# A four-layer graph and expert kernel: another order inside the column of the tridiagonalisation, later waits for mixing matrices and expert weights, and another order of the rows of shares

## The chip, the cores and the metric

The kernel runs on one core of one Trainium2 chip. The metric is the device time of one execution in microseconds (us). A core has TensorE (PE, its weight loads PEld), VectorE (DVE), ScalarE (ACT), GpSimd (POOL) and SyncE (SP), each with its own in-order queue; they wait for each other through semaphores. Here SP issues all plain DMAs, and POOL the indirect ones.

## The reference

The input `x` has 128 batches of 64 nodes of 128 features (8,192 tokens). Four layers are added to it one after the other, each on the layer norm of the sum so far:

```python
x = x + _L0_gnn_ref(_layernorm(x), adj, ...)   # two graph convolutions with adj, then four small LSTMs
x = x + _L0_ffn_ref(_layernorm(x), ...)        # 32 experts, the best one for each token
x = x + _L1_gnn_ref(_layernorm(x), adj, ...)   # mixes nodes with the eigenvectors of a Laplacian
x = x + _L1_ffn_ref(_layernorm(x), ...)        # 8 experts, the best two, weighted by a softmax
```

Three things in it matter here. The third layer needs all eigenvectors `U` of a symmetric 64x64 matrix made from `adj`: `_, U = eigh(L_norm)`, then `U (relu(U^T x W1 + b1) W2 + b2)` over the nodes. The fourth layer sends each token to two experts and adds the two weighted answers ("shares") to the token. Nothing else is computed from the eigenvectors.

## The kernel before, in words

The program is written out by engine: a block each for SP, POOL, DVE, ACT and PE, with counted semaphores between them. In order of time:

- **Tridiagonalisation, beside the first graph layer.** DVE runs 62 columns of a Householder reduction of the 64x64 matrix (lines 770 to 795, `for i in range(NODES - 2)`). All 128 partitions are in use: `QB` holds the accumulated reflections in its lower 64 partitions and the matrix in its upper 64 (`LOW`, `UP`). A column begins when PE has multiplied the vector `YQ` with `QB` (line 1568) into bank 0 of PSUM. DVE copies that row to `ROW` (773), takes the sign of its second element (774), copies one column of `QB`'s upper half to `YB` (775), sums the squares of the tail (776), adds the head's square (779), and asks ACT for a square root (1341). Then it refines the root (554, 555), forms the reflection's head (782), its norm (784), a dot product for every row of `QB` (785), a reciprocal and factors (788 to 793), the next `YQ` (794) and the new `QB` (795), which asks PE for the next product. `ch(...)` is a helper that raises a semaphore with an instruction and lets DVE wait for it before the next one; an instruction without it is followed by the next at once; `ch.made` raises it and `ch.wait` waits later. After every row PE, ACT and DVE do pieces of the graph layer that are placed by column number: sixteen tiles of 512 tokens, a new one every 3.5 columns; `gnn_beside_row` and `gnn_beside_root` hold DVE's pieces, `gnn_after_row` PE's, four 128x128 products each (written as two passes each). The tables of `tiles_at` put one such group of four after a row, except that every seventh column (2, 9, 16, ... 51, eight of them) has two groups, the first product of a tile (1539) and a mix (1530) that waits for DVE's piece `y1s`.
- **LSTMs, then 32 experts.** PE is the busiest engine. DVE computes eigenvalues and then eigenvectors beside them. They end with a copy into `UU` (1152), which raises `mixes_ready` to 1; SP then loads `UU` by four DMAs into the block matrices `MIX_U` and `MIX_UT` (375), which raises it to 65.
- **Second graph layer, beside the routing of the fourth.** Groups of two tiles: means (1748), centring, first weights, `MIX_U` product, second weights, `MIX_UT` product (1733, 1779). DVE writes the normalised rows with the token's number (`token_id`) into `XROW`, and finds each row's place; POOL scatters the rows to `slots` in HBM (516, 128 DMAs) by expert. DVE writes a table of 39 tiles with their expert and first slot (`TAB`, 1239).
- **Eight experts.** 39 tiles of 512 slots. For each SP reads the table with `value_load` into a register and loads the rows (386), the first weights `W1T` (395), a side table `BT` (400) and the second weights `W2T` (406), in two or more buffers each. PE turns the rows (1723), ACT and DVE split them in two parts (1475, 1276), PE makes the two layers of three products each (1786 to 1788). POOL scatters the shares to `shares_out` in HBM (523), whose row is the token's number plus 8,192 for the second choice.
- **End.** When all shares have landed, SP loads them in pairs of tiles (414), 16 DMAs of 512 KB; DVE adds the two shares (1329) and adds them to `X` (1331); SP stores `X` to `out` (423), 8 DMAs of 512 KB. Four pairs of loads go ahead; the load of pair n+4 stands in SP's queue behind the store of pair n.

The order of the work around the change is thus written by hand: SP's queue, POOL's queue, and the column numbers of the graph pieces. PE waits for `mixes_ready >= 65` before the first mean of the second graph layer, and SP waits for the table, for the weights written earlier, and for all 128 scatters (`sent`) before it loads anything for the eight experts. In `XROW` and `X`, block b of a tile holds the tokens 128 b + p on partition p, and `token_id` says so.

Of the kernel before, what the change touches and what calls it, by code (L numbers as in the profile page):

```python
# [13 lines left out]
F32 = mybir.dt.float32  # L14
# [7 lines left out]
P = 128  # L22
# [23 lines left out]
ROW_F = D + 4  # L46
TOKEN, CHOICE, GAP = D, D + 1, D + 2
# [35 lines left out]
def build(nc, xT, xrows, adj, adjT, wg, bg0, bg1, wihT, whhT, bih, bhh, rwT, rb, f0w1, f0b1, f0w2, f0b2,  # L83
          g1w, g1b1, g1b2, wgate, bgate, f1w1, f1w2, f1b, out):
    with ExitStack() as ctx:
        def sb(name, shape, dt=F32):
            return ctx.enter_context(nc.sbuf_tensor(name, shape, dt))
# [143 lines left out]
        SCRATCH = sb("SCRATCH", [P, 15 * 3 * NODES])  # L231
        XB = SCRATCH[:, 0:HALF * SHIFTS].rearrange("p (i k) -> p i k", k=SHIFTS)
# [97 lines left out]
        def _(sp):  # L330
# [48 lines left out]
            sp.wait_ge(S["f1", "side"], 16)  # L379
            sp.wait_ge(S["f1", "sent"], 16 * 2 * TOK // P)  # L380
# [10 lines left out]
            for k in range(TILES1):  # L391
                e = sp.value_load(TAB[0:1, 1, k:k + 1], min_val=0, max_val=E1 - 1)
                if k >= 2:
                    sp.wait_ge(S["f1", "hid"], C1 * (k - 1))
                sp.dma_start(W1T[:, k % 2, :, :].bitcast(F32), wsplit[0, bass.ds(e, 1), :, :, :].rearrange("e p a h -> (e p) a h"))\
                  .then_inc(S["f1", f"w1{k % 2}"], 16)
                if k >= 4:
                    sp.wait_ge(S["f1", "yf"], k - 3)
                    sp.wait_ge(S["f1", "idx"], k - 3)
                sp.dma_start(BT[:, k % 4, :], bsplit[bass.ds(e, 1), :, :].rearrange("e p k -> (e p) k"))\  # L400
                  .then_inc(S["f1", f"bt{k % 4}"], 16)
                if k + 2 < TILES1:
                    load_rows(k + 2)
                if k >= 2:
                    sp.wait_ge(S["f1", "used"], C1 * (k - 1))
                sp.dma_start(W2T[:, k % 2, :, :].bitcast(F32), wsplit[1, bass.ds(e, 1), :, :, :].rearrange("e p a h -> (e p) a h"))\
                  .then_inc(S["f1", f"w2{k % 2}"], 16)
# [4 lines left out]
            def load_pair(n):  # L412
                for c in range(2):
                    sp.dma_start(YIN[:, n % 4, c, :].rearrange("p (b d) -> p b d", d=D),
                                 rows_of(shares_out, c * TOK + n * 2 * TILE)).then_inc(S["f1", f"yin{n % 4}"], 16)
# [15 lines left out]
        def _(pool):  # L431
# [22 lines left out]
            g.iota(token_id[:, :], [[P, TOK // P]], base=0, channel_multiplier=1, allow_small_or_imprecise_dtypes=True)  # L454
# [73 lines left out]
        def _(dve):  # L528
# [18 lines left out]
            def root_twice(ins, x, out, tmp, step=None):  # L547
# [3 lines left out]
                if step is not None:  # L551
                    gnn_beside_root(step)
# [51 lines left out]
            def both(k):  # L604
                return sc[:, k:k + 1]
# [164 lines left out]
            for i in range(NODES - 2):  # L770
                gnn_beside_row(i)
                dve.wait_ge(eig_pe, pe_n[0])
                v.tensor_copy(ROW[:, i:], PS[:, 0, i:NODES])
                ch(v.tensor_scalar(both(10), PS[:, 0, i + 1:i + 2], 0.0, 0.5, ALU.is_ge, ALU.subtract))
# [1091 lines left out]
```

## Time and profile before

| what | value |
|---|---|
| median of three runs (lowest, highest) | 1654.45 us (1646.11, 1654.82) |
| the profiled execution: its own time | 1654.87 us |
| its span, first to last instruction | 1653.1 us |
| mean granted TensorE clock (1 is 2.4 GHz) | 0.842 |
| busy share of PE, DVE, ACT, POOL | 79%, 74%, 41%, 23% |
| chain that ended last, by engine | PE 57%, DVE 27%, POOL 4%, issue 4%, ACT 4%, DMA 2% |

Times inside the execution count from the first instruction. In a timeline row the columns are start, duration, engine, source line, operation, output<-input with shapes, count, and in brackets how long the engine had been idle and what ended that. "PEclk" is the clock granted to TensorE as a share of 2.4 GHz: 0.5 is 1.2 GHz.

### The profile page before, as it was taken

What the parts mean: (1) busy time and instruction counts of PE and PEld (TensorE: products, weight loads), DVE (VectorE), ACT (ScalarE), POOL (GpSimd) and SP (SyncE); (2) the same over time, 40 slices, a digit from 0 to 9 for tenths busy, and PEclk for the clock granted to TensorE, in tenths of its full rate; (3) what the DMA queues carried; (4) which work ended last, traced back from release to release, by engine and by line L of the source; (5) the groups of instructions that cost most, each with busy time, mean ns of one, the idle gap of its engine ahead of it and who ended that gap; (6) DMA issues with size and microseconds to landing.
All of it is one profiled execution on the core that took longest, in us unless ns stands there. A gap on an engine that the chain in (4) does not pass through costs nothing.

```text
span 1653.1 us, 20499 instructions
## 1 busy us (share of the span) xinstructions
PE 1299.3 (79%) x4822; PEld 811.3 (49%) x4822; DVE 1229.8 (74%) x6116; ACT 679.4 (41%) x1364; POOL 378.5 (23%) x401
## 2 busy tenths in 40 slices
PE   3566663787776789989899999997888159999960
PEld 3555553333344443467533333336777148888840
DVE  7888887899989995534798898773666438888854
ACT  2222231554343444431333333332444148888840
POOL 1000000000000000331710000000577726666660
PEclk8555555898988889988899999998889579999985
DMA  9219940000000000000410000000111157777749
GB/s 344 86 45 338 333 136 1 0 0 0 1 0 1 0 1 0 0 1 0 169 36 0 1 0 0 0 1 2 42 53 53 49 171 238 247 248 242 250 127 299
DMA packets 96841, 145.52 MB, mean 88 GB/s; under 512 B 17409, under 2 KB 73889, under 8 KB 95713
## 3 DMA queue, kind: packets, MB, share of 16 engines
q1 hardware_dynamic: 87648, 125.53, 24.1%
q0 software_dynamic: 9088, 18.89, 3.2%
q8 instruction: 30, 0.49, 0.1%
q14 instruction: 75, 0.61, 0.1%
HBM read 76.34 MB, written 67.99 MB: 87 GB/s over the span
## 4 chain that ended last, share of the span: by engine, by line
PE 57%; DVE 27%; POOL 4%; issue 4%; ACT 4%; DMA 2%; SPq 1%; POOLq 0%; ACTq 0%; DVEq 0%
PE PS L1695 8%; PE PS L1685 7%; PE PS L1625 6%; PE PS L1632 6%; PE PS L1786 4%; PE PS L1788 4%; PE PS L1787 4%; POOL slots L516 4%; PE PS L1687 2%; PE PS L1723 2%; PE PS L1733 2%; PE PS L1568 2%; PE PS L1664 1%; DVE REC L847 1%; ACT sc L1341 1%
## 5 line engine op out<-in xcount | busy, mean ns | idle before, releaser
L1625 PE MATMUL PS<-Hh,WL 128*128 x504 | 225.6, 600 | 59.2 <-ACT CX L1392 42.1
L1625 PEld LDWEIGHTS PS<-Hh,WL 128*128 128x128 f32 x504 | 105.8, 214 | 172.9 <-issue 161.0
L523 POOL DMA_INDIRECT shares_out<-NXT,SEND x156 | 159.5, 1023 | 116.0 <-DVE NXT L1298 76.5
L478 POOL TENSOR_TENSOR X<-X,Hh 128x512 f32<-128x512 f32 x16 | 26.5, 1692 | 688.2 <-DVE Hh L966 688.2
L1429 ACT ACTIVATE CX<-PS,B 128x512 f32<-128x512 f32 x128 | 87.2, 685 | 189.0 <-PE PS L1687 188.9
L516 POOL DMA_INDIRECT slots<-XROW,SLOT x128 | 123.9, 968 | 90.7 <-DVE SLOT L1215 50.4
L1695 PE MATMUL PS<-CX,W 128*128 128x512 f32 x256 | 141.9, 641 | 0.0
L1632 PE MATMUL PS<-NX,WL 128*128 128x512 f32 (+1 forms) x288 | 123.1, 575 | 22.8 <-DVE NX L966 22.8
L1315 DVE TENSOR_TENSOR HIDL<-NX,HIDH 128x512 fp32r<-128x512 f32 x156 | 109.1, 699 | 42.2 <-ACT NX L1487 38.4
L1685 PE MATMUL PS<-Hh,W 128*128 (+1 forms) x256 | 133.2, 602 | 1.2 <-ACT WL L1410 0.9
L1486 ACT ACTIVATE HIDH<-PS,BT 128x512 fp32r<-128x512 f32 x156 | 107.3, 688 | 35.1 <-PE PS L1788 23.4
L1392 ACT ACTIVATE CX<-PS,BLS 128x512 f32<-128x512 f32 (+1 forms) x126 | 76.4, 635 | 108.7 <-PE PS L1632 57.4
L1568 PE MATMUL PS<-QB,YQ 64*128 64x64 f32 (+42 forms) x128 | 39.5, 397 | 100.8 <-DVE QB L795 99.5
L1392 ACT ACTIVATE SQ<-PS,BLS 128x512 f32<-128x512 f32 (+1 forms) x126 | 76.8, 637 | 75.7 <-PE PS L1632 60.8
L1487 ACT ACTIVATE NX<-PS,BT 128x512 f32<-128x512 f32 x156 | 106.1, 680 | 0.0
L1341 ACT ACTIVATE sc<-sc,eps_c 128x1 f32<-128x1 f32 (+1 forms) x63 | 18.6, 295 | 208.8 <-DVE sc L779 205.8
L1632 PEld LDWEIGHTS PS<-NX,WL 128*128 128x128 f32 x288 | 58.6, 208 | 83.5 <-issue 40.8
L1568 PEld LDWEIGHTS PS<-QB,YQ 64*128 64x128 f32 x128 | 31.0, 300 | 117.8 <-DVE QB L795 116.4
L499 POOL TENSOR_TENSOR X<-X,SQ 128x512 f32 x16 | 20.3, 1270 | 266.8 <-ACT SQ L1435 266.8
L1685 PEld LDWEIGHTS PS<-Hh,W 128*128 128x128 f32 x256 | 46.7, 190 | 63.8 <-issue 63.3
L1530 PE MATMUL PS<-MIX_A,SQ 128*128 128x128 f32 x256 | 63.5, 428 | 10.3 <-DVE SQ L567 10.1
L1786 PE MATMUL PS<-XH,W1T 128*128 128x512 f32 x156 | 65.9, 422 | 2.4 <-DMA W1T<-wsplit 2.4
(461 smaller groups left out, 3014.6 us busy)
## 6 DMA issues: line engine op xcount, KB each, us to landing
slots<-LG SPq DMA_DIRECT2D x30, 1188.0 KB, 16.3
W1T<-wsplit SPq DMA_DIRECT2D x39, 512.0 KB
W2T<-wsplit SPq DMA_DIRECT2D x39, 512.0 KB, 4.5
XR<-slots SPq DMA_DIRECT2D x39, 264.0 KB, 2.7
XROW<-shares_out SPq DMA_DIRECT2D x16, 512.0 KB, 6.9
X<-xT SPq DMA_DIRECT2D x4, 1024.0 KB, 10.5
W<-f1w SPq DMA_DIRECT2D x2, 2048.0 KB, 12.1
wsplit<-W1T SPq DMA_DIRECT2D x8, 512.0 KB, 2.9
```

Of the source, the lines that this page charges most:

```text
L516: g.indirect_dma_start(slots, bass.IndirectOffsetOnAxis(ap=SLOT[:, h, j:j + 1], axis=0), XROW[:, h * G1 + u, q, :], None).then_inc(S["f1", ...
L523: g.indirect_dma_start(shares_out, bass.IndirectOffsetOnAxis(ap=SEND[:, k % SENDS, q:q + 1], axis=0), BACK[:, k % 2, q * P:(q + 1) * P], N ...
L1315: v.tensor_tensor(HIDL[:, j % RING, :], NX[:, j % RING, :], HIDH[:, j % RING, :].bitcast(F32), ALU.subtract)\
L1392: last = a(GT[u][:, k, 0:cols], PS[:, 4 * u + k, 0:cols], ACT.Tanh if k == 2 else ACT.Sigmoid, bias=BLS[:, p - 1, k:k + 1])
L1486: a(HIDH[:, j % RING, :], PS[:, 1 + j % 3, :], ACT.Gelu, bias=BT[:, k % 4, c:c + 1])
L1487: a(NX[:, j % RING, :], PS[:, 1 + j % 3, :], ACT.Gelu, bias=BT[:, k % 4, c:c + 1]).then_inc(S["f1", "act"], 1)
L1568: mm(PS[:, 0, i:NODES], YQ[:, 0:1].broadcast_to([NODES, P]), QB[0:NODES, i:], start=True, stop=True)\
L1625: ins = mm(wide(PS[:, 4 * u + k, :], p), WIH[:, p - 1, k, :], window(p, i, u, t), start=True, stop=(t == 0))
L1632: mm(wide(PS[:, 4 * u + k, :], p), WHH[:, p - 1, k, :], wide(HS[:, u, :], p), start=False, stop=True).then_inc(L[p, "gate"], 1)
L1685: mm(PS[:, k % 4, :], W10[:, c, :], Hh[:, tok(g * GROUP + u)], start=True, stop=False)
L1695: mm(PS[:, 4 + u, :], W20[:, c, :], CX[:, j % 4, :], start=(c == 0), stop=False)\
L1786: mm(out, wh, xh, start=start, stop=False)
```

## The change

The column's instructions are put in another order. The copy of the row is waited for, then the square of the whole tail with the head is summed in one instruction and handed to ACT; the sum without the head, the sign, and the flag follow behind that. The copy into `YB` moves behind the refined root. The maximum with 1e-30 moves from the norm to the tail's sum, and the products of the factors are taken in another order. PE's wait for the loaded mixing matrices moves from the first mean to the first product with `MIX_U`; before the mean it waits only for `UU`. SP loads the weights and the side table of the first tile and the first weights of the second ahead of its wait for the scatters; `load_weights` and `load_side` read the table at every call. `token_id` now numbers the tokens so that the eight rows of a pair of tiles that lie on one partition adjoin in `shares_out`, and the loads of shares take them as one piece of 4 KB per partition where they took eight of 512 B.

```diff
+SIDE = 2 * TILE // P
...
+        JUNK = SCRATCH[:, TILE:TILE + NODES]
...
+            def load_weights(k, w):
+                e = sp.value_load(TAB[0:1, 1, k:k + 1], min_val=0, max_val=E1 - 1)
+                sp.dma_start((W1T, W2T)[w][:, k % 2, :, :].bitcast(F32),
+                             wsplit[w, bass.ds(e, 1), :, :, :].rearrange("e p a h -> (e p) a h"))\
+                  .then_inc(S["f1", f"w{w + 1}{k % 2}"], 16)
+
+            def load_side(k):
+                e = sp.value_load(TAB[0:1, 1, k:k + 1], min_val=0, max_val=E1 - 1)
...
+            load_weights(0, 0)
+            load_side(0)
+            load_weights(0, 1)
+            load_weights(1, 0)
             sp.wait_ge(S["f1", "sent"], 16 * 2 * TOK // P)
...
             for k in range(TILES1):
-                e = sp.value_load(TAB[0:1, 1, k:k + 1], min_val=0, max_val=E1 - 1)
                 if k >= 2:
                     sp.wait_ge(S["f1", "hid"], C1 * (k - 1))
-                sp.dma_start(W1T[:, k % 2, :, :].bitcast(F32), wsplit[0, bass.ds(e, 1), :, :, :].rearrange("e p a h -> (e p) a h"))\
...
+                    load_weights(k, 0)
...
+                if k >= 1:
+                    load_side(k)
                 if k + 2 < TILES1:
                     load_rows(k + 2)
                 if k >= 2:
                     sp.wait_ge(S["f1", "used"], C1 * (k - 1))
...
+                if k >= 1:
+                    load_weights(k, 1)
...
-                    sp.dma_start(YIN[:, n % 4, c, :].rearrange("p (b d) -> p b d", d=D),
-                                 rows_of(shares_out, c * TOK + n * 2 * TILE)).then_inc(S["f1", f"yin{n % 4}"], 16)
+                    first = c * TOK + n * 2 * TILE
+                    sp.dma_start(YIN[:, n % 4, c, :],
+                                 shares_out[first:first + 2 * TILE, :].rearrange("(p b) d -> p (b d)", b=SIDE))\
+                      .then_inc(S["f1", f"yin{n % 4}"], 16)
...
-            g.iota(token_id[:, :], [[P, TOK // P]], base=0, channel_multiplier=1, allow_small_or_imprecise_dtypes=True)
+            g.iota(token_id[:, :].rearrange("p (n b) -> p n b", b=SIDE), [[SIDE * P, NT // 2], [1, SIDE]], base=0,
+                   channel_multiplier=SIDE, allow_small_or_imprecise_dtypes=True)
...
                 dve.wait_ge(eig_pe, pe_n[0])
-                v.tensor_copy(ROW[:, i:], PS[:, 0, i:NODES])
-                ch(v.tensor_scalar(both(10), PS[:, 0, i + 1:i + 2], 0.0, 0.5, ALU.is_ge, ALU.subtract))
+                alpha, tail, below = PS[:, 0, i + 1:i + 2], both(11), PS[:, 0, i + 2:NODES]
+                square, root, head = both(8), both(9), ROW[:, i + 1:i + 2]
+                act_n[0] += 1
+                ch(v.tensor_copy(ROW[:, i:], PS[:, 0, i:NODES]))
+                v.tensor_tensor_reduce(out=RSQ[:, i + 1:], in0=ROW[:, i + 1:], in1=PS[:, 0, i + 1:NODES], scale=1.0,
+                                       scalar=0.0, op0=ALU.mult, op1=ALU.add, accum_out=square).then_inc(eig_sq, 1)
+                v.tensor_tensor_reduce(out=JUNK[:, i + 2:], in0=ROW[:, i + 2:], in1=below, scale=1.0,
+                                       scalar=0.0, op0=ALU.mult, op1=ALU.add, accum_out=tail)
+                signed = ch.made(v.tensor_scalar(both(10), alpha, 0.0, 0.5, ALU.is_ge, ALU.subtract))
+                gnn_beside_root(i)
+                dve.wait_ge(eig_act, act_n[0])
+                inverse = ch.made(v.reciprocal(both(12), root))
+                ch.wait(signed)
+                v.tensor_scalar(both(13), tail, 1e-30, -2.0, ALU.is_gt, ALU.mult)
+                ch.wait(inverse)
+                twice = ch.made(v.scalar_tensor_tensor(root, both(12), square, root, ALU.mult, ALU.add))
+                v.tensor_scalar(tail, tail, 1e-30, None, ALU.max)
                 v.tensor_copy(YB[UP, :], QB[UP, i + 1:i + 2])
-                ch(v.tensor_tensor_reduce(out=RSQ[:, i + 2:], in0=ROW[:, i + 2:], in1=PS[:, 0, i + 2:NODES], scale=1.0,
-                                          scalar=0.0, op0=ALU.mult, op1=ALU.add, accum_out=both(11)))
-                alpha, tail = PS[:, 0, i + 1:i + 2], both(11)
-                root_twice(v.scalar_tensor_tensor(both(8), ROW[:, i + 1:i + 2], ROW[:, i + 1:i + 2], tail, ALU.mult, ALU.add),
-                           both(8), both(9), both(12), i)
-                head = ROW[:, i + 1:i + 2]
-                ch(v.scalar_tensor_tensor(head, both(9), both(10), alpha, ALU.mult, ALU.add))
-                v.tensor_scalar(both(13), tail, 0.0, -2.0, ALU.is_gt, ALU.mult)
+                ch.wait(twice)
+                ch(v.scalar_tensor_tensor(head, root, both(10), alpha, ALU.mult, ALU.add))
                 squared = ch.made(v.scalar_tensor_tensor(both(14), head, head, tail, ALU.mult, ALU.add))
-                ch.made(v.tensor_tensor_reduce(out=RSQ[:, i + 1:], in0=QB[:, i + 1:], in1=ROW[:, i + 1:], scale=1.0,
-                                               scalar=0.0, op0=ALU.mult, op1=ALU.add, accum_out=both(15)))
+                dot = ch.made(v.tensor_tensor_reduce(out=RSQ[:, i + 1:], in0=QB[:, i + 1:], in1=ROW[:, i + 1:], scale=1.0,
+                                                     scalar=0.0, op0=ALU.mult, op1=ALU.add, accum_out=both(15)))
                 ch.wait(squared)
-                ch(v.tensor_scalar(both(14), both(14), 1e-30, None, ALU.max))
-                ch(v.reciprocal(both(14), both(14)))
+                ch.made(v.reciprocal(both(14), both(14)))
+                ch.wait(dot)
                 v.scalar_tensor_tensor(both(16), both(13), 0.5, head, ALU.mult, ALU.mult)
-                ch(v.tensor_tensor(both(14), both(14), both(13), ALU.mult))
+                ch(v.tensor_tensor(both(15), both(15), both(13), ALU.mult))
+                factor = ch.made(v.tensor_tensor(both(15), both(15), both(14), ALU.mult))
                 v.tensor_tensor(OFF[:, i + 1:i + 2], both(16), alpha, ALU.add)
-                ch(v.tensor_tensor(both(15), both(15), both(14), ALU.mult))
+                ch.wait(factor)
                 v.scalar_tensor_tensor(YQ[:, :], ROW[UP, i + 1:i + 2], sc[UP, 15:16], YB[UP, :], ALU.mult, ALU.add)
...
             pe.wait_ge(S["f0", "out"], 1)
-            pe.wait_ge(mixes_ready, 1 + 4 * 16)
+            pe.wait_ge(mixes_ready, 1)
...
                     pe.wait_ge(S["g1", "sd"], g + 1)
+                    if g == 0:
+                        pe.wait_ge(mixes_ready, 1 + 4 * 16)
                     pieces(g, SQ, MIX_U[:, :], 4, "y1s", "m1")
```

## Rows read from the trace of the kernel before

**Rows 1.** Line 773, the copy that begins a column: count, first and last start.

```profile
L773 DVE COPY ROW<-PS x62: 160/193/225, 11.5 to 279.7; 128x64 f32<-128x64 f32 x1, 128x63 f32<-128x63 f32 x1, 128x62 f32<-128x62 f32 x1, 128x61 f32<-128x61 f32 x1
```

**Rows 2.** Timeline of DVE, one column in the middle of the tridiagonalisation.

```profile
163.05 0.19 DVE L773 COPY ROW<-PS 128x30 f32<-128x30 f32 x1 [0.72 <-PE PS L1568]
...
163.34 0.15 DVE L775 COPY YB<-QB 64x1 f32<-64x1 f32 x1
163.50 0.18 DVE L776 CUSTOM_DVE_ANT_0 RSQ<-ROW,PS 128x28 f32<-128x28 f32 x1
...
163.73 0.22 DVE L779 SCALAR_TENSOR_TENSOR sc<-ROW,sc 128x1 f32<-128x1 f32 x1
164.31 0.17 DVE L554 RECIPROCAL sc<-sc 128x1 f32<-128x1 f32 x1 [0.36 <-ACT sc L1341]
164.51 0.22 DVE L555 SCALAR_TENSOR_TENSOR sc<-sc 128x1 f32<-128x1 f32 x1
164.76 0.22 DVE L782 SCALAR_TENSOR_TENSOR ROW<-sc,PS 128x1 f32<-128x1 f32 x1
...
165.08 0.21 DVE L784 SCALAR_TENSOR_TENSOR sc<-ROW,sc 128x1 f32<-128x1 f32 x1
165.21 0.18 DVE L785 CUSTOM_DVE_ANT_0 RSQ<-QB,ROW 128x29 f32<-128x29 f32 x1
...
165.71 0.16 DVE L790 SCALAR_TENSOR_TENSOR sc<-sc,ROW 128x1 f32<-128x1 f32 x1
165.79 0.15 DVE L791 TENSOR_TENSOR sc<-sc 128x1 f32<-128x1 f32 x1
165.98 0.15 DVE L792 TENSOR_TENSOR OFF<-sc,PS 128x1 f32<-128x1 f32 x1
...
166.24 0.22 DVE L794 SCALAR_TENSOR_TENSOR YQ<-ROW,sc,YB 64x1 f32<-64x1 f32 x1
166.47 0.25 DVE L795 SCALAR_TENSOR_TENSOR QB<-ROW,sc,QB 128x29 f32<-128x29 f32 x1
```

**Rows 3.** Busy time in stretches: PE, PEld, DVE, ACT, POOL, PEclk, DMA share, GB/s.

```profile
144.76:149.18 4.42, 4.35 (x19) 3.99 (x19) 3.98 (x26) 1.21 (x2) 0.00 (x0) 0.50 1.06 330
83.20:87.48 4.28, 3.75 (x18) 3.46 (x18) 3.84 (x26) 1.21 (x2) 0.00 (x0) 0.63 0.00 0
```

**Rows 4.** Timeline around the start of the second graph layer.

```profile
1117.59 0.11 POOL L506 MEMSET KEEPS<- 128x8 f32 x1
...
1120.93 3.48 PE L1748 MATMUL PS<-X,mean_w 128*128 128x512 f32 x4 [4.21 <-DMA MIX_UT<-UU]
...
1129.44 2.49 PE L1733 MATMUL PS<-MIX_U,SQ 128*128 128x128 f32 x16 [1.41 <-DVE SQ L1260]
```

**Rows 5.** Timeline around the start of the eight experts.

```profile
1307.12 0.20 DVE L1239 CAST TAB<-EQ 128x78 int32<-128x78 f32 x1
...
1334.73 1.49 SPq L386 DMA_DIRECT2D XR<-slots  x2
...
1339.12 0.69 DVE L1276 TENSOR_TENSOR XL<-PS,XH 128x512 fp32r<-128x512 f32 x1 [31.80 <-ACT XH L1475]
...
1340.83 0.77 PE L1786 MATMUL PS<-XH,W1T 128*128 128x512 f32 x1 [2.37 <-DMA W1T<-wsplit]
```

**Rows 6.** Timeline in mid-stage, one tile's weights issued and used; then line 406's landing.

```profile
1398.76 0.34 SPq L395 DMA_DIRECT2D W1T<-wsplit  x1
...
1405.22 0.39 PE L1786 MATMUL PS<-XH,W1T 128*128 128x512 f32 x1
...
DMA to landing us min/median/max: 3.5/4.5/5.8
```

**Rows 7.** DMA packets in 1609-1653 us, in 20-41 us; line 414's issues.

```profile
DMA packets 24960, 12.58 MB, mean 286 GB/s; under 512 B 384, under 2 KB 24960, under 8 KB 24960
...
DMA packets 2900, 8.58 MB, mean 408 GB/s; under 512 B 1531, under 2 KB 2022, under 8 KB 2278
...
L414 SPq DMA_DIRECT2D XROW<-shares_out x16: 388/1690/2227, 1609.2 to 1639.4; - x16
```

More of the change, by code:

```diff
@@ L379, in _ @@
             sp.wait_ge(S["f1", "side"], 16)
+            def load_weights(k, w):
[5 more added lines that the diff above has]
+                e = sp.value_load(TAB[0:1, 1, k:k + 1], min_val=0, max_val=E1 - 1)
+                sp.dma_start(BT[:, k % 4, :], bsplit[bass.ds(e, 1), :, :].rearrange("e p k -> (e p) k"))\
+                  .then_inc(S["f1", f"bt{k % 4}"], 16)
+            load_weights(0, 0)
+            load_side(0)
+            load_weights(0, 1)
+            load_weights(1, 0)
             sp.wait_ge(S["f1", "sent"], 16 * 2 * TOK // P)
@@ L391, in _ @@
             for k in range(TILES1):
-                e = sp.value_load(TAB[0:1, 1, k:k + 1], min_val=0, max_val=E1 - 1)
                 if k >= 2:
                     sp.wait_ge(S["f1", "hid"], C1 * (k - 1))
-                sp.dma_start(W1T[:, k % 2, :, :].bitcast(F32), wsplit[0, bass.ds(e, 1), :, :, :].rearrange("e p a h -> (e p) a h"))\
-                  .then_inc(S["f1", f"w1{k % 2}"], 16)
+                    load_weights(k, 0)
                 if k >= 4:
@@ L399, in _ @@
                     sp.wait_ge(S["f1", "idx"], k - 3)
-                sp.dma_start(BT[:, k % 4, :], bsplit[bass.ds(e, 1), :, :].rearrange("e p k -> (e p) k"))\
-                  .then_inc(S["f1", f"bt{k % 4}"], 16)
+                if k >= 1:
+                    load_side(k)
                 if k + 2 < TILES1:
@@ L405, in _ @@
                     sp.wait_ge(S["f1", "used"], C1 * (k - 1))
-                sp.dma_start(W2T[:, k % 2, :, :].bitcast(F32), wsplit[1, bass.ds(e, 1), :, :, :].rearrange("e p a h -> (e p) a h"))\
-                  .then_inc(S["f1", f"w2{k % 2}"], 16)
+                if k >= 1:
+                    load_weights(k, 1)
             def rows_of(array, first):
@@ L545, in ask, with root_twice @@
                 ins.then_inc(eig_req, 1)
-            def root_twice(ins, x, out, tmp, step=None):
+            def root_twice(ins, x, out, tmp):
                 act_n[0] += 1
                 ins.then_inc(eig_sq, 1)
-                if step is not None:
-                    gnn_beside_root(step)
                 dve.wait_ge(eig_act, act_n[0])
```

## The prediction, made before the changed kernel was run

> **What bounds the kernel now.** I read the page first: the chain that ended last is PE for more than half and DVE for a quarter, so no engine bounds the whole and each edit is priced in its own stage. Then the line that begins a column: 62 columns from 11.5 to 279.7 us, 61 steps of 4.40 us [rows 1]. The timeline of one column [rows 2] is to be read for gaps between starts: DVE has no pause but one of 0.36 us, for ACT's square root. A column ends when 795 does (166.72, 3.67 us after its first start); PE's product and the way back take 0.72. So DVE's chain bounds this stage, not the sum of its work, except in the eight columns with two PE groups: there PE worked 4.35 of the 4.42 us from one row product to the next, at the low clock [rows 3], as long as DVE's column. The timelines at the three later places of the change show a wait that ends last in each: PE waits 4.21 us for the loaded mixing matrices [rows 4], PE waits 2.37 us for the first `W1T` [rows 5], and in the last 44 us nothing runs but transfers and short adds [rows 7].
>
> **The column.** Prices from [rows 2], start to start. An instruction that waits for the one before it starts its duration plus 0.03 to 0.04 later (791 to 792: 0.19; 555 to 782: 0.25; 554 to 555: 0.20; the summing 776 to 779: 0.23). One that doesn't wait starts sooner: 0.08 (790 to 791), 0.13 behind one with a pointer scalar (784 to 785). But where one side has 64 partitions and the other 128, the next starts only when the first has ended: `YB` to 776 took 0.16 for 0.15 of work, 794 to 795 0.23 for 0.22.
>
> - *Row to reciprocal.* Old: 163.05 to 164.31, 1.26. New: the waited copy 0.23, the sum handed to ACT 0.19, and from there the same 0.36 by way of ACT: 0.78. The second sum and the sign start at 0.35 and 0.47 and end at 0.62, under ACT's work. Gain 0.48.
> - *Reciprocal to head.* Old 0.45. New: root at 0.20, the maximum at 0.33, ending at 0.48; then the copy into `YB`, on 64 partitions: it starts at 0.49, and the head, back on 128, at 0.65. The root is ready at 0.45, so 0.20 is lost: the copy's old cost has moved here.
> - *Head to the end of 795.* Old: 164.76 to 166.72, 1.96. New, from the head's start: norm 0.25, dot product 0.38, reciprocal 0.50 under the dot product, released at 0.61; 790 at 0.61, the first factor at 0.69, the second at 0.88, `OFF` at 0.95, ending at 1.10; `YQ` on 64 partitions at 1.11, 795 at 1.34 to 1.59. Gain 0.37: the maximum and one factor have left the chain.
>
> Sum 0.48 - 0.20 + 0.37 = 0.65 a column, 4.39 to 3.74; 62 columns give 40.3 us. Off this: in the eight double columns PE still needs its 4.42, so they gain nothing (8 x 0.65 = 5.2); in 16 columns a piece of the graph layer (0.35 us on DVE) now starts at 0.55 behind the sign and pushes the reciprocal by some 0.04 (0.6). ACT's and the other PE groups fit: one group ends about 3.03 after the row, the next row product may start at about 3.08. **34.5 us.** Ends: 30 if single groups also come late by some 0.3 us; 45 if `YB` is covered after all (62 x 0.17 = 10.5). In one of the double columns part ran at the high clock (granted 0.63, 3.75 us busy [rows 3]); there PE would release the column earlier. With denser PE work that may happen oftener; I count none.
>
> **The mixing matrices.** PE now needs only `UU` and POOL's last memset, which ends at 1117.70 [rows 4], so the first mean starts near 1117.8 and not at 1120.93: 3.1 us. The matrices land at about 1120.8, and their first use moves from 1129.44 to 1126.3, so 5 us of other work cover them; without that cover the gain would be gone. PE's idle time shrinks to about 1 us: if the granted clock then stays high, the four passes of 3.48 us at 0.5 take half (up to 1.7 more). At the low end 0, if POOL's end is what counts. I take **3.1**; POOL's scatters later follow the stage's pace and move along.
>
> **The first expert weights.** The table stands at 1307.3, SP's first row load is issued at 1334.73 [rows 5], so four loads of half a megabyte or less have over 20 us behind POOL's scatters. `XL` ends at 1339.81, the product starts at 1340.83: **1.0 us** (0 to 1.0), after which `XL` is last. In return every tile reads the table three more times or two. Two row loads with one read between them took 1.49 [rows 5], at 0.34 an issue [rows 6] that is 0.81 a read. The read for `W1T` now stands behind the wait for `hid`, and the side table, next rows and `W2T` stand behind it in SP's queue. A tile's `W1T` was issued 6.46 before its use; `W2T` lands in 4.5, at most 5.8 [rows 6]. Less 0.81 leaves 5.65: enough for the median, not quite for the longest. I take nothing.
>
> **The shares.** 24 transfers of 512 KB (12.58 MB) went in pieces of 512 B at 286 GB/s; the loads of 20 to 41 us, in larger pieces, ran at 408 GB/s [rows 7]. A load cost SP 1.69 us to issue; one of 4 KB pieces (`W1T`) 0.34. With 8.39 MB at 408 and the 4.19 MB of stores at 286 the stage would take 20.6 + 14.7 = 35.3 instead of 44, but start and end, some 2.5 us without full traffic, stay, and reads now meet stores. I take **6**; ends 0 (the traffic is bound as it is) and 9. The Trainium skill, "DMA: Bandwidth & Descriptors", Specifications, gives 512 B as the smallest transfer for line rate. By that rule larger pieces bring nothing here; the two rates speak against it, though their sources differ.
>
> **Sum.** 34.5 + 3.1 + 1.0 + 6 = 44.6. The profiled execution took 1654.87, its span 1653.1; it lies 0.4 above the median. 1654.9 - 44.6 = **1610**. The LSTMs and the 32 experts begin earlier and are otherwise as before.
>
> **The rivals.**
> 1. *The cover is better than I count* (`YB` hidden, or the double columns at the high clock): 10.5 more, 1600. For: one double column did run partly at the high clock. Against: each of the two changes to and from 64 partitions in the column is paid in full.
> 2. *Larger pieces bring nothing at the end*: 1616. For: the DMA queues were always full there. Against: rows 7.
> 3. *The first part does less than it says*: PE or the waits hold 0.4 a column instead of 0.65, some 14 us: 1624. For: PE's single groups end within 0.05 of the next product.
> 4. *`W1T` comes late in every tile* because of the table read: at 0.4 us in 37 tiles, 15 us: 1625. It decides if landing takes over 5.65.
> 5. *The other side: nothing is covered on DVE.* If every instruction starts only when the one before has ended, the new column is longer: sum, tail's sum and sign end after ACT, reciprocal at 0.84; then 0.20, 0.19, 0.25, 0.19, 0.19 to the head; 0.25, 0.25, 0.23, 0.20 and four of 0.19 to `YQ`; 0.23 and 0.25: about 4.04 against 3.67. 62 x 0.37 = 23 us more, with 10 gained elsewhere: 1668. It becomes slower than before from 0.16 lost a column. Against: 790 lasts 0.16 and 791 starts after 0.08. The Trainium skill, "VectorE: DVE Perf Modes", "Rules for kernel authors", says to minimise the count of operations, not the semaphores, since the pipeline drains anyway; the count here stays at 19 before and after. By that rule the fifth rival holds; the trace does not agree, with its 0.08.
>
> **How the numbers follow.** Chances: forecast 0.53, rival 1 0.13, rival 2 0.12, rival 3 0.09, rival 4 0.08, rival 5 0.03, something unseen 0.02. The first five are all faster. The forecast's own range is 1604 to 1617. From 1598 to 1625 it takes in rivals 1 and 2, and about half of 3 and 4 with the clock's part; about 0.2 is left out. A measurement of this kernel can tell about 0.5% (8 us) from no change: faster by more 0.92, within 0.04, slower 0.04.
>
> **What would show it.** Right: starts of line 773's successor 3.7 us apart, but about 4.4 in columns 2, 9, 16 and so on; the head 0.65 behind the first reciprocal; the first mean within 1 us of `UU`; no wait for `W1T` at the first product; load issues of 0.34 us at the end and a tail of about 38 us. Wrong: a column above 4.0, waits of PE for `W1T` in mid-stage, or a tail still at 286 GB/s.

## The result, and the profile after

The changed kernel takes 1609.03 us (median of 4 runs, 1608.36 to 1609.92) against 1654.4. The measured ratio is 0.9745, with a 95% interval from 0.9718 to 0.9771; the two medians alone give 0.9726, which lies inside it. Forecast were 1610, between 1598 and 1625. The profiled execution took 1608.8, with a span of 1607.0.

The span can be cut at the same marks before and after; each mark is the start of an instruction in [rows 1, 4, 5, 7] or below.

| stretch | before | after | gain | forecast |
|---|---|---|---|---|
| 61 columns, from row copy to row copy | 268.2 | 233.0 | 35.2 | 34.5 |
| last of these to the first mean | 841.2 | 838.2 | 3.0 | 3.1 |
| first mean to the table | 186.2 | 186.0 | 0.2 | 0 |
| table to the first product of the experts | 33.7 | 33.7 | 0.0 | 1.0 |
| first product to the first load of shares | 268.4 | 268.6 | -0.2 | 0 |
| first load of shares to the end | 43.9 | 36.0 | 7.9 | 6 |
| sum | | | 46.1 | 44.6 |

**The column.** The changed kernel's row copy (it is now line 792), count, shortest, median and longest in ns, first and last start:

```profile
L792 DVE COPY ROW<-PS x62: 159/192/225, 11.5 to 244.5; 128x64 f32<-128x64 f32 x1, 128x63 f32<-128x63 f32 x1, 128x62 f32<-128x62 f32 x1, 128x61 f32<-128x61 f32 x1
```

One column in the timeline of the changed kernel; it answers to [rows 2], and is one element wide less:

```profile
147.93 0.19 DVE L792 COPY ROW<-PS 128x29 f32<-128x29 f32 x1
148.15 0.18 DVE L793 CUSTOM_DVE_ANT_0 RSQ<-ROW,PS 128x28 f32<-128x28 f32 x1
...
148.38 0.29 ACT L1367 ACTIVATE sc<-sc,eps_c 128x1 f32<-128x1 f32 x1 [2.97 <-DVE sc L793]
...
148.70 0.16 DVE L800 RECIPROCAL sc<-sc 128x1 f32<-128x1 f32 x1 [0.19 <-ACT sc L1367]
...
148.90 0.22 DVE L804 SCALAR_TENSOR_TENSOR sc<-sc 128x1 f32<-128x1 f32 x1
...
149.04 0.15 DVE L805 TENSOR_SCALAR sc<-sc 128x1 f32<-128x1 f32 x1
149.20 0.15 DVE L806 COPY YB<-QB 64x1 f32<-64x1 f32 x1
...
149.37 0.22 DVE L808 SCALAR_TENSOR_TENSOR ROW<-sc,PS 128x1 f32<-128x1 f32 x1
...
150.48 0.22 DVE L820 SCALAR_TENSOR_TENSOR YQ<-ROW,sc,YB 64x1 f32<-64x1 f32 x1
150.71 0.25 DVE L821 SCALAR_TENSOR_TENSOR QB<-ROW,sc,QB 128x28 f32<-128x28 f32 x1
...
151.68 0.19 DVE L792 COPY ROW<-PS 128x28 f32<-128x28 f32 x1
```

Read the starts against the forecast. Reciprocal 0.77 behind the row (0.78 forecast), head 0.67 behind the reciprocal (0.65), the last instruction starts 1.34 behind the head (1.34), the next row is 3.75 behind this one (3.74). The copy into `YB` starts when the maximum has ended (149.19), and the head when the copy has ended (149.35): both changes between 64 and 128 partitions are paid, as said. (Both instructions on 64 partitions in this column read from partition 64 on, so these rows can't tell the number of partitions from the place where they begin.) The Trainium skill, "VectorE: DVE Perf Modes", "Two Vector instructions with no wait between them", has a rule for it: an instruction whose operands begin in another quadrant of 32 partitions than those before it is held until all earlier ones have finished. These rows agree; the page gives no price.

The double columns stayed the exception. Busy time in three stretches of the changed kernel, from one row copy to the next: a double column, the one behind it, and a plain one (columns as in [rows 3]):

```profile
155.40:159.68 4.28, 4.28 (x19) 4.00 (x19) 3.46 (x25) 1.21 (x2) 0.00 (x0) 0.50 1.02 335
159.68:163.22 3.54, 1.89 (x10) 1.59 (x10) 3.19 (x23) 2.61 (x11) 0.00 (x0) 0.88 1.03 332
144.17:147.93 3.76, 2.63 (x11) 2.28 (x11) 3.29 (x24) 0.78 (x2) 0.00 (x0) 0.50 1.03 336
```

In the first PE is busy for all of the 4.28 us, at the low level (granted 0.50, that is 1.2 GHz). Behind it the granted clock is 0.88 for one column, and that column is 0.2 shorter than its neighbours: the forecast had this clock beside its sum and counted none. The eight double columns take 4.13 to 4.32 (4.13 to 4.49 before), the eight behind them 3.50 to 3.86.

**The mixing matrices.** Timeline of the changed kernel at the start of the second graph layer, which answers to [rows 4]:

```profile
1081.69 0.28 DVE L1178 COPY UU<-PS 64x128 f32<-64x128 f32 x1 [0.53 <-PE PS L1742]
...
1082.74 3.78 PE L1774 MATMUL PS<-X,mean_w 128*128 128x512 f32 x4 [1.09 <-POOLq L525]
...
1086.32 3.21 PE L1759 MATMUL PS<-G1W,CX 128*128 128x128 f32 x16
...
1092.62 1.62 PE L1759 MATMUL PS<-MIX_U,SQ 128*128 128x128 f32 x6 [1.41 <-DVE SQ L1286]
```

The first mean starts 1.05 behind `UU`; POOL's last preparation is what ends its wait now, and the first product with `MIX_U` waits for `SQ`, not for the matrices. It comes 9.88 behind the mean where it came 8.51 [rows 4]: the means take 3.78 instead of 3.48 and the first weights 3.21 instead of 2.10, with the granted clock at 0.51 from 1082 to 1087 us, near the lower level. Up to the table nothing of that is left: mean to table is 186.0 against 186.2.

**The weights.** Timeline of the changed kernel from the table to the first product, which answers to [rows 5]:

```profile
1268.73 0.20 DVE L1265 CAST TAB<-EQ 128x78 int32<-128x78 f32 x1
...
1270.11 0.37 SPq L384 DMA_DIRECT2D W1T<-wsplit  x1
1270.34 0.95 POOL L534 DMA_INDIRECT slots<-XROW,SLOT  x1 [0.30 <-issue]
...
1273.82 0.34 SPq L384 DMA_DIRECT2D W1T<-wsplit  x1
1276.47 0.96 POOL L534 DMA_INDIRECT slots<-XROW,SLOT  x1 [5.18 <-issue]
...
1297.23 2.54 SPq L403 DMA_DIRECT2D XR<-slots  x3
...
1301.67 0.69 DVE L1302 TENSOR_TENSOR XL<-PS,XH 128x512 fp32r<-128x512 f32 x1 [32.74 <-ACT XH L1501]
...
1302.42 0.80 PE L1814 MATMUL PS<-XH,W1T 128*128 128x512 f32 x1 [1.41 <-DVE XL L1302]
```

The first product now waits for `XL`, and comes 5.19 behind the row load where it came 6.10 [rows 5]: 0.9 gained there, of the 1.0 forecast. But POOL stands still for 5.18 us before one of its scatters, 6.13 from start to start, while the weights are being loaded. Before, the same scatter had a pause as well, of 4.10 from start to start:

```profile
1309.59 0.95 POOL L516 DMA_INDIRECT slots<-XROW,SLOT  x1 [0.31 <-issue]
1313.69 0.97 POOL L516 DMA_INDIRECT slots<-XROW,SLOT  x1 [3.15 <-issue]
```

So 2.0 were lost there; gained were the 0.9, some 0.3 of SP's time behind the last scatter, and 0.9 because POOL happened to stand further on when the table came (its scatter ahead of the pause starts 1.61 behind the table, before 2.47). From the table to the product it is 33.7 as before.

**The shares.** SP's queue in the changed kernel at the end, and its DMA traffic in 40 slices of 1567 to 1607 us (busy share of the DMA engines in tenths, then the rate); both answer to [rows 7]:

```profile
1571.04 3.92 SPq L430 DMA_DIRECT2D XROW<-shares_out  x8
...
1579.34 1.73 SPq L430 DMA_DIRECT2D XROW<-shares_out  x2
```

```profile
DMA  1011097999999999999999999999999999999990
GB/s 66 0 66 66 0 152 299 418 348 401 410 410 401 406 307 344 368 349 418 422 383 345 423 418 385 346 416 414 396 345 410 422 395 336 347 348 345 326 311 22
DMA packets 10720, 12.78 MB, mean 320 GB/s; under 512 B 432, under 2 KB 8624, under 8 KB 10720
```

While only loads run the rate is about 400 GB/s (348 to 418 in the seven slices from 1574 us on), and it falls to some 340 where stores, still in pieces of 512 B, run alone.

### The profile page after: what moved, and what is told of

It is laid out like the page before. It is cut to its first block, busy times and chain, and to the rows that moved or that the text cites. A ratio compares the mean times of both kernels' runs of the same rounds, so it can differ in the third digit from the quotient of the medians.

```text
span 1607.0 us, 20795 instructions
## 1 busy us (share of the span) xinstructions
PE 1297.6 (81%) x4822; PEld 809.3 (50%) x4822; DVE 1210.9 (75%) x6178; ACT 680.3 (42%) x1364; POOL 378.0 (24%) x401
## 4 chain that ended last, share of the span: by engine, by line
PE 60%; DVE 26%; POOL 5%; issue 4%; ACT 4%; DMA 1%; SPq 1%; POOLq 0%; ACTq 0%; DVEq 0%
PE PS L1721 8%; PE PS L1711 7%; PE PS L1651 6%; PE PS L1658 5%; PE PS L1814 4%; PE PS L1816 4%; PE PS L1815 4%; POOL slots L534 4%; PE PS L1713 3%; PE PS L1749 2%; PE PS L1594 2%; PE PS L1759 2%; PE PS L1690 1%; DVE REC L873 1%; PE PS L1535 1%
```

## The experiments

**Each part undone.** Four kernels in which one part of the change is as it was before, and the other three stay. The edits are the removed and added lines of the change, reversed: the column's instructions; `token_id` and the loads of shares; the wait

```diff
-            pe.wait_ge(mixes_ready, 1)
+            pe.wait_ge(mixes_ready, 1 + 4 * 16)
```

and the four early loads with `load_weights` and `load_side`.

> Only the column has its old order; the other three edits stay. Chain theory: columns back at 4.3 to 4.5 us, the last copy of a row at 279.7 us instead of 244.5, 1609 + 35 = 1644 us. Rival, that the column gave only what the rule of drained pipelines leaves (nothing, the rest being luck with the granted clock): 1609 to 1615.

> Tokens numbered and shares loaded as before, in pieces of 512 B; the rest as changed. If the larger pieces bring what the tails of the two profiles differ by (43.9 and 36.0 us from the first load to the end): 1609 + 8 = 1617. If pieces of 512 B already run at line rate and the tail shrank by chance: 1609.

> PE waits for the loaded mixing matrices before the first mean again. Theory of cover: 3 us more, 1612. Rival, from the profile after: the first mean began 3.1 us earlier, but PE stayed at the low clock until the products of the first weights (3.21 us where they took 2.10), so that half is given back: 1610 to 1611.

> SP loads no weights before all rows are scattered, as before. Theory of the prediction: the first product waits 1 us for W1T again, 1610. Rival, from the profile after: POOL paused 5.18 us before its 113th scatter where it had paused 3.15, while the early loads were on the DMA queues; without them the pause is back at 3 us, and the whole is 1 us faster: 1608.

Measured: 1643.8 us without the new column, 1613.84 without the new order of the shares, 1611.89 without the late wait for the matrices, 1605.56 without the early weights; ratios to the kernel before 0.9949 [0.9927, 0.9972], 0.9769 [0.9734, 0.9804], 0.9753 [0.9718, 0.9788] and 0.9715 [0.9679, 0.9751]. Against 1609.0 the parts are thus worth 34.8, 4.8, 2.9 and -3.5, which is 39.0 together and not the 45.4 of the whole change. The changed kernel was not run again beside these four, the kernel before took 1651.9 beside them and not 1654.4, and the intervals reach 4 to 6 us to either side: the times show the first part and do not settle the other three.

What each part does at its place is read from the profiles. Without the new column the 61 columns take 268.6 us instead of 233.0 (35.6). With the old shares the stretch from the first load to the end takes 42.6 instead of 36.0 (6.6). With the old wait the stretch from the last row copy to the table takes 1027.7, as in the kernel before (1027.4); in the twelve profiles of kernels with the new wait it takes 1019.6 to 1024.4 (1024.2 in the changed kernel), so the wait is worth 3 us or more. That this stretch differs by almost 5 us between kernels that have the same code in it is why small differences in time say little here. The first three parts are gains near the forecast or above it. The fourth looks like a loss in time, and its profile shows the pause back at 4.10. Timeline of the kernel without early weights:

```profile
1266.22 0.20 DVE L1252 CAST TAB<-EQ 128x78 int32<-128x78 f32 x1
...
1268.69 0.96 POOL L521 DMA_INDIRECT slots<-XROW,SLOT  x1 [0.30 <-issue]
1272.79 0.97 POOL L521 DMA_INDIRECT slots<-XROW,SLOT  x1 [3.14 <-issue]
...
1300.44 0.76 PE L1801 MATMUL PS<-XH,W1T 128*128 128x512 f32 x1 [2.66 <-DMA W1T<-wsplit]
```

From the table to the product this is 34.2, not less than the 33.7 with early weights. So the pause does not make the 3.5: in this profile, which ends 2.9 earlier than that of the changed kernel, the table alone comes 2.5 earlier, and the last experiment comes back to that.

**The weights behind the pause.** SP issues the early loads only when POOL has issued its 116th scatter (counted from 1; the pause stands before the 114th, which the expectations call 113):

```diff
+            sp.wait_ge(S["f1", "passed"], 1)
             load_weights(0, 0)
...
+                        if (h, u, q) == (GROUPS1 - 1, 0, 1):
+                            g.nop().then_inc(S["f1", "passed"], 1)
```

> The changed kernel, but SP issues the four early weight loads only when POOL is past its 116th scatter, thus behind the pause that POOL makes before index 113. Theory: the 1.5 MB of loads that run during that pause are what makes it 6.1 instead of 4.1 us between starts; behind it they do not, so the pause is 4.1 again, the first product still waits for XL and not for W1T, the row load is issued about 2 us earlier after the table, and the time is about 1606.5 against 1609. Rival (the pause has grown for a reason of its own, such as the later clock or the order of the slots): it stays at 6.1 and the time at 1609. If the loads now lengthen single scatters instead, the last scatter comes as late as before and the time is 1609 with a pause of 4.1.

Measured: 1606.58 us, ratio 0.9715 [0.9701, 0.9728], 2.4 less than the changed kernel. Its timeline:

```profile
1267.07 0.20 DVE L1268 CAST TAB<-EQ 128x78 int32<-128x78 f32 x1
...
1269.54 0.95 POOL L535 DMA_INDIRECT slots<-XROW,SLOT  x1 [0.30 <-issue]
1273.63 0.96 POOL L535 DMA_INDIRECT slots<-XROW,SLOT  x1 [3.14 <-issue]
...
1275.49 0.37 SPq L384 DMA_DIRECT2D W1T<-wsplit  x1
...
1299.44 0.79 PE L1817 MATMUL PS<-XH,W1T 128*128 128x512 f32 x1 [1.41 <-DVE XL L1305]
```

The pause is 4.09, and the loads, issued 2 us behind it, lengthen no later scatter: each follows the one before by 1.26 or 1.27. From the table to the product 32.4, that is 1.3 less than in the kernel before, and `XL` is still what is waited for. The pause was lengthened by loads that ran during it; the rival falls. All profiles agree: with the loads during the pause it is 5.98 to 6.30 from start to start in eight kernels, without them 4.09 to 4.14 in six profiles. They also show what the early loads are worth as the change has them: from the table to the product 33.3 to 34.4 in those eight, 33.7 to 34.4 in the three without early loads, thus nothing that can be told apart; only behind the pause it is 31.4 to 32.4.

**The copy into `YB` elsewhere.** It is made behind the sign, while ACT takes the root, or, in columns with a short piece of the graph layer there, before the wait for PE's row; where the long piece stands behind the sign it stays:

```diff
+                in_place, early = bool(tiles_at(i, 2)), bool(tiles_at(i, 1))
+                if early:
+                    dve.wait_ge(eig_req, pe_n[0])
+                    v.tensor_copy(YB[UP, :], QB[UP, i + 1:i + 2])
                 dve.wait_ge(eig_pe, pe_n[0])
...
                 signed = ch.made(v.tensor_scalar(both(10), alpha, 0.0, 0.5, ALU.is_ge, ALU.subtract))
+                if not in_place and not early:
+                    v.tensor_copy(YB[UP, :], QB[UP, i + 1:i + 2])
```

> The changed kernel, but the copy into YB no longer stands between the refined root and the head: it is made while DVE waits for ACT's root, or, in the columns with a piece of the graph layer there, while it waits for PE's row; only in the columns with the larger piece it stays. Theory: the two changes between 128 and 64 partitions around that copy cost 0.16 to 0.20 us in each column, so a column where it moved goes from 3.75 to about 3.58 between rows of the same kind, the head comes 0.49 behind the reciprocal instead of 0.67, some 46 columns gain 7 us, and the time is about 1602 against 1609. The double columns, where PE ends last, gain nothing. Rival (the 0.20 has another cause, or PE holds the column at 3.75): the column stays at 3.7 to 3.75 and the time at 1609.

Measured: 1601.44 us, ratio 0.9679 [0.9666, 0.9692], 7.6 less than the changed kernel. A column in its timeline:

```profile
144.43 0.15 DVE L801 TENSOR_SCALAR sc<-PS 128x1 f32<-128x1 f32 x1
144.62 0.15 DVE L803 COPY YB<-QB 64x1 f32<-64x1 f32 x1
144.78 0.16 DVE L806 RECIPROCAL sc<-sc 128x1 f32<-128x1 f32 x1
...
145.23 0.21 DVE L815 SCALAR_TENSOR_TENSOR ROW<-sc,PS 128x1 f32<-128x1 f32 x1
```

The reciprocal is no later than it was (0.78 behind the row at 144.00), and the head comes 0.45 behind it instead of 0.67. The 61 columns take 226.2 instead of 233.0. So the term of 0.20 that the forecast put against the second step was real, and it was not needed.

**No double columns.** The first product of every second tile is made in quarters, one behind each of four rows:

```diff
                 for t in tiles_at(step, -1):
-                    first_product(t)
+                    if t % 2 == 0:
+                        first_product(t)
+                for t in range(1, NT, 2):
+                    for q in range(4):
+                        if step == max(0, first_step(t) - 4 + q):
+                            first_quarter(t, q)
```

> The changed kernel, but the first product of every second tile is made in four quarters of 128 columns behind the rows of four columns, one quarter each, so that no column has two whole groups of PE any more. Theory: the double columns take 4.13 to 4.32 because PE ends last there; without them they fall to 3.75, which gives 8 x 0.45 = 3.6 us, and the columns behind them, which were short by 0.1 to 0.2 at the high clock that the dense work brought, lose up to 1.6: 2 to 4 us, thus about 1606. Rival (the quarters push PE's single groups beyond the next row, 0.87 us more PE work in each of four columns at the low clock): those columns go from 3.75 to 4.0 or more and the stage gains nothing or gets longer: 1609 to 1617.

Measured: 1606.49 us, ratio 0.9712 [0.9699, 0.9726], 2.5 less. Busy time in the stretches of the same two columns as above, once double and the one behind it:

```profile
154.56:158.31 3.75, 3.43 (x13) 2.79 (x13) 3.48 (x25) 1.21 (x2) 0.00 (x0) 0.50 1.02 336
158.31:162.03 3.72, 2.61 (x11) 2.21 (x11) 3.27 (x23) 2.61 (x11) 0.00 (x0) 0.50 1.02 333
```

The double column has gone from 4.28 to 3.75, and the one behind it has lost its high clock: 3.72 instead of 3.54. Both halves of the theory are there, and the net is within its 2 to 4 us.

**Nothing covered on DVE.** The same instructions in the same order, but each waits until the one before it has ended; in short:

```diff
-                v.tensor_tensor_reduce(out=JUNK[:, i + 2:], in0=ROW[:, i + 2:], in1=below, scale=1.0,
-                                       scalar=0.0, op0=ALU.mult, op1=ALU.add, accum_out=tail)
+                dve.wait_ge(eig_sq, act_n[0])
+                ch(v.tensor_tensor_reduce(out=JUNK[:, i + 2:], in0=ROW[:, i + 2:], in1=below, scale=1.0,
+                                          scalar=0.0, op0=ALU.mult, op1=ALU.add, accum_out=tail))
...
-                v.tensor_scalar(tail, tail, 1e-30, None, ALU.max)
-                v.tensor_copy(YB[UP, :], QB[UP, i + 1:i + 2])
+                ch.wait(twice)
+                ch(v.tensor_scalar(tail, tail, 1e-30, None, ALU.max))
+                ch(v.tensor_copy(YB[UP, :], QB[UP, i + 1:i + 2]))
```

> The changed kernel, but in the column every instruction of DVE waits until the one before it has ended, as the fifth rival supposed it to be anyway. The order and the count of instructions stay. Theory (an instruction that waits for nothing starts 0.07 to 0.13 us after the one before, so that seven or eight of the column's instructions lie under others): the first rival chain's working gives about 4.04 us of DVE instead of 3.02 to 3.1 before PE's part, less what already waited; from the rows, some seven starts go from 0.10 to 0.20 and the second sum and the sign still lie under ACT, so a column grows by 0.4 to 0.6 us, 62 columns by 25 to 37, and the time is 1634 to 1646. Rival (the pipeline drains between any two instructions, waits or not, so waits cost nothing beside that): 1609 to 1612.

Measured: 1675.12 us, ratio 1.014 [1.0107, 1.0173]: slower than the kernel before, and 66 us slower than the changed one. A column in its timeline:

```profile
167.82 0.19 DVE L792 COPY ROW<-PS 128x33 f32<-128x33 f32 x1
...
168.69 0.17 DVE L802 RECIPROCAL sc<-sc 128x1 f32<-128x1 f32 x1
...
169.71 0.22 DVE L812 SCALAR_TENSOR_TENSOR ROW<-sc,PS 128x1 f32<-128x1 f32 x1
...
171.67 0.25 DVE L828 SCALAR_TENSOR_TENSOR QB<-ROW,sc,QB 128x32 f32<-128x32 f32 x1
```

From row copy to last instruction 3.85 instead of 2.78: 0.10 more to the reciprocal, 0.35 to the head, 0.62 behind it. Each instruction starts its duration plus 0.03 to 0.04 behind the one before. The 1.07 a column, times 62, make the 66. The expectation's 25 to 37 was too small: it took 4.04 from the fifth rival and then subtracted starts that the 4.04 already held. The rival's own sum, 4.04 against 3.02, is right to 0.05. The Trainium skill, "VectorE: DVE Perf Modes", "The DRAIN you can't avoid", says that a semaphore behind each of eight copies cost nothing, as the pipeline drains between any two in any case; it adds that an instruction which is not held starts earlier. These rows agree with the addition and not with the price of nothing: for instructions of 0.15 to 0.25 us the waits cost 66 us, and the measurement decides.

**Small pieces, but two queues that issue them.** The old order of the shares, with the second shares' loads issued by ACT:

```diff
+            for n in range(NT // 2):
+                if n >= 4:
+                    act.wait_ge(S["f1", "fin"], n - 3)
+                first = TOK + n * 2 * TILE
+                act.dma_start(YIN[:, n % 4, 1, :].rearrange("p (b d) -> p b d", d=D),
```

> The changed kernel with the old order of the shares (pieces of 512 B), but the loads of the second shares are issued by ACT's queue instead of SP's, so that no engine needs 1.7 us of issuing for every 512 KB. Theory (the size of the pieces sets the rate: with the old order the DMA engines were full at 290 GB/s, with 4 KB pieces they moved over 400): the rate while only loads run stays at 290 GB/s, the stretch from the first load to the end stays at about 42 us, and the time is about 1614, as with the old order and one queue. Rival (SP's issuing set the rate, 512 KB in 1.7 us being 308 GB/s): the rate goes to 350 or more, the stretch to 37 to 39, and the time to about 1609.

Measured: 1614.68 us, ratio 0.9777 [0.9745, 0.9809], as with one queue (1613.84). Its DMA traffic in 40 slices of 1578 to 1590 us, and the same view of the kernel with the old order and one queue, 1567 to 1612 us:

```profile
DMA  9999999999999999999999999999999999999999
GB/s 283 295 283 294 290 287 295 290 287 292 292 288 294 285 292 294 285 294 285 294 292 285 297 290 285 292 289 309 346 348 348 341 348 352 345 348 347 345 346 348
```

```profile
DMA  1038999999999999999999999999999999999930
GB/s 58 0 92 264 325 290 291 290 289 291 290 291 290 289 290 308 348 346 307 292 347 347 317 295 334 347 346 294 319 347 339 306 311 347 348 346 308 304 102 0
```

From some 4 us behind the first issue on, loads in pieces of 512 B run at 290 GB/s with the DMA engines 90% busy or more, whoever issues them; in pieces of 4 KB the same bytes ran at about 400. The size of the pieces set the rate. SP's 1.7 us for a load went with the traffic and did not set it: in the changed kernel the first eight took 3.92 together, and later pairs 1.73 to 3.58.

**Three edits together, and again without early weights.** `YB` elsewhere, quarters, and the weights behind the pause; then the same kernel a second time, beside one with no early weights at all.

> The changed kernel with the three edits together: the copy into YB elsewhere, the weights loaded behind POOL's pause, the first products of every second tile in quarters. If each acts in its own place: 7 + 2.5 + 3 less, thus about 1597. Rival (PE ends last in most columns as soon as DVE's chain is shorter, 3.58 with a quarter more of PE work): the column stays near 3.75 and only the pause is gained, about 1606.

> The same kernel as all_three, a second time, beside the next one: 1594.8 again, within 2 us, and from the table to the first product 31.4 to 32.4 us.

> all_three without early weights: every load of the first tile behind the scatters again, as in the kernel before. Theory A (loads behind POOL's pause gain what the trace shows at the place: XL is last and not W1T, one issue less ahead of it): from the table to the first product 33.7 to 34.3 us, and the time 1.3 to 2.5 us longer than all_three's. Theory B (what the stage before the scatters gains or loses by the granted clock decides, and the early loads bring nothing that can be measured): the time is the same as all_three's within 1 us or shorter, with the pause at 4.1 us in both.

Measured: 1594.81 us (1591.98 to 1600.26), ratio 0.965 [0.9635, 0.9664], then 1596.53, 0.9652 [0.9633, 0.9672]; without early weights 1597.82, 0.9657 [0.9642, 0.9672]. All beat both kernels, the changed one by 11 to 14 us. At its place the edit shows: table to product 31.4 with the weights behind the pause, 34.4 without, where the product waits 3.00 us for `W1T`; 1.0 of the 3.1 is POOL standing further on when the table comes, and 2.1 the edit. In the time 1.3 us are seen, well inside both intervals, so the runs do not settle what the early weights are worth in the end. What can hide them is seen in the two profiled executions of the same kernel. Busy time in 27.3 us at the start of the second graph layer (the first mean starts at 1071.13 and at 1070.41), first execution, then second:

```profile
1071.10:1098.40 27.30, 23.89 (x140) 18.97 (x140) 9.75 (x21) 9.58 (x29) 0.00 (x0) 0.88 0.01 3
```

```profile
1070.65:1097.95 27.30, 23.99 (x132) 19.43 (x133) 8.47 (x15) 8.06 (x23) 0.00 (x0) 0.81 0.02 3
```

Mean to table takes 183.5 in the first, where the granted clock is 0.88 in this window, and 186.1 in the second, where it is 0.81, in one and the same kernel. The profile of the changed kernel without early weights, further above, has 0.88 and 183.0, that of the changed kernel 0.81 and 186.0. The clock of this window is not the cause by itself: the kernel before has 0.88 there as well, and so have the three kernels that lack the new column, the new order of the shares, or the new wait, and these four take 186.0 to 186.5. What makes the difference stays open. But most of the 3.5 us that the kernel without early weights seemed to gain (2.5 stand ahead of the table, where its edit does nothing) is of the size of a difference that one kernel has with itself, and need not be the edit.

## Why the prediction was right, point by point

- **The bound.** Outside the double columns DVE's chain bounds the column: undoing the column alone gives back 35 of the 45 us, and lengthening the chain by 1.07 a column lengthens the kernel by 66 us.
- **The column's three steps** were right to 0.02 each in the column shown. The sum, 34.5, measured 35.2. The double columns, where nothing was counted, gained 0.7 together, and the eight columns behind them, with the high clock that was noted and not counted, 0.7 more than 0.65 each; against that only 61 of the 62 steps lie between the two marks.
- **The mixing matrices**: 3.1 forecast, 3.0 in the trace up to the first mean, 3.5 up to the table in the profile with the old wait (2.9 in its time, which is inside the noise). The further 1.7 from a clock that stays high did not come: the means ran longer, not shorter (3.78).
- **The first weights** were the step that failed, though by 1 us only (1.0 forecast, 0.0 in the trace): "four loads of half a megabyte or less have over 20 us behind POOL's scatters" gave the loads as free, because nobody waits for them. The last wait did change as forecast, from `W1T` to `XL`. But the loads were not beside idle queues: they ran during a pause of POOL, and made it 2.0 longer. The pause stood in the trace of before, 4.10 us among scatters of 1.26, and was not read. The second half of this term held: no product of PE waits for `W1T` in mid-stage, and the 156 first products last 423 ns in the mean against 422.
- **The shares**: 6 forecast, 7.9 in the trace, where the sum by rates gave 8.7 and the rest was taken off for start and end and for reads that meet stores. Too much was taken off: with loads and stores mixed the traffic still ran at 307 to 423 GB/s. Undoing it made the stretch 6.6 longer and the time 4.8. The 0.34 us that a load was to take SP did not come: the first eight took 0.49 each and the later ones up to 1.79 (half of a pair's 3.58).
- **The rivals.** The first (cover better than counted) was not there, but moving the copy into `YB` made two thirds of it true, 7.6 of 10.5 us. The second falls by 290 against about 400 GB/s with the DMA engines full both times. The Trainium skill, "DMA: Bandwidth & Descriptors", Specifications, with its 512 B for line rate, does not agree with these rows. The third and fourth did not occur. The fifth was priced right to 7 us, and its mechanism was absent: made by hand it gives 1675 where 1668 was worked out with 10 gained elsewhere.
- **Mechanism and luck.** The column, three quarters of the gain, was right as a mechanism. That the total came within 1 us was in part luck: the weights gave 1.0 less and the shares 1.9 more than forecast, and the stretch from the last row copy to the table differs by more than that between kernels with the same code in it.

## What to carry to other kernels

Price a chain of short instructions by starts, not by durations: an instruction that waits for nothing adds 0.07 to 0.13 us where a waited one adds 0.19 to 0.26, unless one of the two works on 64 partitions and the other on 128, and then its place is under somebody else's work, as the 7.6 us of `YB` show. A load that nobody waits for is not free if it runs during a pause of POOL's indirect DMAs: look what POOL does in that stretch, and shift the load behind it. Where the DMA engines are full, read the size of the pieces before the number of issues: 290 GB/s with 512 B, on one queue or two, and about 400 with 4 KB.

## What was not expected of the hardware

POOL's indirect DMAs have a pause of 4.10 us, against 1.26 from one to the next, before the 114th of the scatters to `slots`, and a second one before the 114th of the scatters to `shares_out`, 128 scatters later (3.70 in the changed kernel, 4.57 before). In every run the first stands at the same scatter; 1.5 MB of loads by SP during it made it 5.98 to 6.30. What POOL does in it was not tried. And the granted clock of a stage is not fixed by its code: 0.88 or 0.81 in 27 us at the start of the second graph layer, in executions of one kernel. Up to the table these two differ by 2.6 us, for a reason that these runs do not show.
